# Cross-attention reordered around one key tile at a time, with scores by head in two halves of the array

## The edit

Scores: each pair's matmul becomes two, one for each head, on rows 0 to 50 and 64 to 114 of the array, with 64 columns each and into different banks; the maximum rows stand in both halves. A tile's scores fill two banks of four (two tiles in flight), and one exponential covers both. The maxima keep one buffer of two banks instead of two. Queries, contexts and stacks have three buffers; one set of query rows serves the maxima and the scores, so it is no longer copied, and GpSimd zeroes its maximum rows. Keys are projected 39 tiles ahead, written and read as whole rows of 1601, and evacuated by ScalarE once instead of twice; GpSimd makes the first part. All slots are written out without a loop, with the order of a slot: scores, maximum step, other work, maximum step, values of the tile before.

```diff
+MISC = {-39: ("k", 0), -35: ("k", 1), -34: ("k", 2), -31: ("k", 3), -20: ("v", 0), -14: ("v", 1), -12: ("v", 2),
+        -11: ("v", 3), -4: ("m", 0), -3: ("m", 1), 16: ("o", 0)}
+MAX_AT = {(-18, 0): 0, (-18, 1): 1, (-17, 1): 2, (-16, 0): 3, (-15, 0): 4, (-14, 0): 5, (-14, 1): 6, (-13, 1): 7,
+          (-12, 1): 8, (-11, 0): 9, (-10, 0): 10, (-10, 1): 11, (-9, 1): 12, (-8, 1): 13, (-7, 0): 14, (-6, 0): 15}
+SPLIT_M = -5
+ZERO_Q = -25
+LOADS = {-46: "ctx", -28: "k_write", -27: "q", -26: "k_read"}
...
-        score = [psb(f"score{i}") for i in range(2)]
-        maxps = [ctx.enter_context(nc.psum_tensor(f"maxps{i}", [P, 2, 512], F32)) for i in range(2)]
+        score = ctx.enter_context(nc.psum_tensor("score", [P, 4, 512], F32))
+        maxps = ctx.enter_context(nc.psum_tensor("maxps", [P, 2, 512], F32))
...
-                nc.scalar.activation(kf[j % 2][:, 0:w], bank[:, 0:w], ACT.Identity, bias=bk[:, 0:1])
-                nc.scalar.activation(kparts[:, HI, lo:hi], bank[:, 0:w], ACT.Identity, bias=bk[:, 0:1])\
+                nc.scalar.activation(kf[j % NKF][:, 0:w], bank[:, 0:w], ACT.Identity, bias=bk[:, 0:1])\
                     .then_inc(k_evac, 1)
...
+                    nc.scalar.activation(
+                        probs[tile % NPR][0:n, :],
+                        score[0:n, 2 * (tile % 2):2 * (tile % 2) + 2, :].rearrange("k a c -> k (a c)"),
+                        ACT.Exp).then_inc(exp_done, 1)
...
-                if not (known == 0 and s < 2):
-                    pe.wait_ge(max_red, b * 16 + (s - 1))
+                if not (first and s == 0):
+                    pe.wait_ge(max_red, b * 16 + s)
...
+                for pair in range(NPAIR):
+                    for a in range(2):
+                        rows = slice(64 * a, 64 * a + MROWS + AROWS)
+                        last = nc.tensor.matmul(score[0:n, 2 * u + a, pair * SQ:(pair + 1) * SQ],
+                                                kst[buf][rows, pair, t * P:t * P + n],
+                                                q[buf][rows, pair * P + a * SQ:pair * P + (a + 1) * SQ],
                                                 start=True, stop=True)
-                    last.then_inc(score_ready, 1)
+                last.then_inc(score_ready, 1)
...
+                for pos in range(FIRST, LAST):
+                    score_tile(pos)
+                    maxima(pos, 0)
+                    other(pos)
+                    maxima(pos, 1)
+                    value_tile(pos - 1)
```

More of the change, by code:

```diff
@@ L35 @@
 NCH = 4
-NKST = 2
+NB3 = 3
+NKF = 3
+NPR = 4
 MID, HI, LO = 0, 1, 2
@@ L219, in all_true, with batch_at, misc_at, maxima_at @@
         return eng.value_load(self.keep["flag_i"][0:1, 0:1]) == 1
+MISC = {-39: ("k", 0), -35: ("k", 1), -34: ("k", 2), -31: ("k", 3), -20: ("v", 0), -14: ("v", 1), -12: ("v", 2),
[5 more added lines that the diff above has]
+LOADS = {-46: "ctx", -28: "k_write", -27: "q", -26: "k_read"}
+FIRST = -26
+TILES = NB * KT
+LAST = TILES + 4
+PRIMED = (("k", 0), ("k", 1), ("k", 2), ("k", 3), ("v", 0), ("v", 1))
+def batch_at(pos, off):
+    b = (pos - off) // KT
+    return b if (pos - off) % KT == 0 and 0 <= b < NB else None
+def misc_at(pos):
+    for off, (kind, n) in MISC.items():
+        b = batch_at(pos, off)
+        if b is not None and not (b == 0 and (kind, n) in PRIMED):
+            return kind, b, n
+    return None
+def maxima_at(pos, place):
+    for (off, where), step in MAX_AT.items():
+        b = batch_at(pos, off)
+        if where == place and b is not None:
+            return b, step
+    return None
+def misc_before(pos):
+    for back in range(pos - 1, FIRST - 1, -1):
+        if misc_at(back):
+            return misc_at(back)
+    return "v", 0, 1
 def cross_attention(nc, keep, drams, w, late_in):
@@ L304, in evacuated @@
                 eng.wait_ge(att_done, b * 2 + 2)
[L306 to L323, removed]
         def batches(eng, body):
@@ L346, in load_q @@
                         src = q_scr[a, 2 * j:2 * j + 2].rearrange("s r p n -> (s r) p n")[:, :, bass.ds(b * SQ, SQ)]
-                        sp.dma_start(dst, src).then_inc(qmax_in, 16)
-            def copy_q(p):
-                for a in range(2):
[L351 to L363, removed]
+                        sp.dma_start(dst, src).then_inc(q_in, 16)
@@ L364, in stack_k, with write_k, read_k @@
+            def write_k(b, first):
+                if not first:
+                    sp.wait_ge(kst_in, b * 96)
+                sp.wait_ge(k_split, b * 4 + 4)
+                for a in range(2):
+                    sp.dma_start(k_scr[a, :, :, :, 0:SK].rearrange("s r p n -> (r p) s n"),
+                                 kparts[64 * a:64 * a + 64, :, 0:SK]).then_inc(k_scr_in, 16)
+            def read_k(b, buf):
+                sp.wait_ge(k_scr_in, b * 32 + 32)
                 for j, (s0, s1) in enumerate(K_PARTS):
@@ new lines, in sync_program @@
+                later()
+                for pos in range(FIRST, LAST):
+                    for off, what in LOADS.items():
+                        b = batch_at(pos, off)
+                        if b is None or b == 0 or (what == "ctx" and b < NB3):
+                            continue
+                        if what == "ctx":
+                            sp.wait_ge(v_done, (b - NB3 + 1) * 4)
+                            load_ctx(b, b % NB3)
+                        elif what == "k_write":
+                            write_k(b, False)
+                        elif what == "q":
+                            if b >= NB3:
+                                sp.wait_ge(score_ready, (b - NB3 + 1) * KT)
+                            load_q(b, b % NB3)
+                        else:
+                            if b >= NB3:
+                                sp.wait_ge(score_ready, (b - NB3 + 1) * KT)
+                            else:
+                                sp.wait_ge(ones_in, b + 1)
+                            read_k(b, b % NB3)
@@ L460, in ones, with split_k, zero_q @@
                 pool.wait_ge(ones_in, n + 1)
+            def split_k(b, j, first):
+                lo, hi = CH[j]
+                w = hi - lo
+                part = lambda n: kparts[:, n, lo:hi]
+                f = kf[j % NKF][:, 0:w]
+                if j == 0 and not first:
+                    pool.wait_ge(k_scr_in, b * 32)
+                pool.wait_ge(k_evac, b * 4 + (j + 1))
+                if not isinstance(b, int):
+                    pool.sem_inc(split_begun, 1)
+                nc.gpsimd.tensor_copy(part(HI), f).then_inc(k_chain, 1)
+                pool.wait_ge(k_chain, b * 12 + (3 * j + 1))
+                nc.gpsimd.tensor_tensor(krest[:, 0:w], f, part(HI), ALU.subtract).then_inc(k_chain, 1)
+                nc.gpsimd.tensor_tensor(part(MID), f, part(HI), ALU.subtract).then_inc(k_chain, 1)
+                pool.wait_ge(k_chain, b * 12 + (3 * j + 3))
+                nc.gpsimd.tensor_tensor(part(LO), krest[:, 0:w], part(MID), ALU.subtract).then_inc(k_split, 1)
+            def zero_q(buf, ready, splits):
+                pool.wait_ge(k_split, splits)
+                pool.wait_ge(score_ready, ready)
+                if not isinstance(ready, int):
+                    pool.sem_inc(split_begun, 1)
+                pool.memset(q[buf][0:MROWS, :].bitcast(F32), 0.0)
+                pool.memset(q[buf][64:64 + MROWS, :].bitcast(F32), 0.0).then_inc(q_zero, 1)
             query.gpsimd(pool)
@@ L464, in pool_program @@
             for j in range(NCH):
-                split_k(pool, 0, j)
-            pool.wait_ge(k_split, NCH)
+                split_k(0, j, True)
             pool.wait_ge(query.fmin_done, 1)
             pool.wait_ge(query.fsum_done, 1)
+            pool.wait_ge(query.q_stored[1], 2 * NSLOT * 16)
             ones(1)
+            ones(2)
             with pool.If(query.all_true(pool)):
-                def body(i, r, p, known, s):
-                    if known is None or known + 2 < NB:
-                        for j in range(NCH):
-                            split_k(pool, i + 2, j)
-                iterations(pool, body)
+                splits = NCH
+                for pos in range(FIRST, LAST):
+                    b = batch_at(pos, ZERO_Q)
+                    if b is not None and b >= NB3:
+                        zero_q(b % NB3, (b - NB3 + 1) * KT, splits)
+                        pool.wait_ge(q_zero, b - NB3 + 1)
+                    item = misc_at(pos)
+                    if item and item[0] == "k":
+                        split_k(item[1], item[2], False)
+                        splits = item[1] * NCH + item[2] + 1
             with pool.Else():
                 def body(b, r, half, known):
-                    for j in range(NCH if known != 0 else 0):
-                        split_k(pool, b, j)
+                    if known != 0:
+                        zero_q(0, b * KT, b * NCH)
+                        pool.wait_ge(q_zero, b)
+                        for j in range(NCH):
```

(110 more changed lines are left out.)

296 lines of the change are left out of this document (98 added, 198 removed).

## The program it belongs to

```python
# x: 32 x 64 x 128, ctx: 32 x 1601 x 128, mask: 32 x 64 x 1601 (all true in these inputs), 16 heads of 8
q, k, v = split_heads(layernorm(x) @ Wq.T + bq), split_heads(ctx @ Wk.T + bk), split_heads(ctx @ Wv.T + bv)
scores = einsum('bhqd,bhkd->bhqk', q, k) / sqrt(8)
scores = where(mask, scores, 1e-9)
attn = softmax(scores, axis=-1)
x = x + einsum('bhqk,bhkd->bhqd', attn, v).transpose(...).reshape(...) @ Wo.T + bo
x = x + linear_attention(layernorm(x));  x = x + experts(layernorm(x))
```

## The kernel as it stood

| | |
|---|---|
| time, median of 3 | 1373.49 us (1371.33 to 1376.06) |
| profiled execution, its own time | 1374.71 us |
| its span | 1372.9 us, 38201 instructions |
| TensorE matmul busy | 1213.3 us (88%), 14090 instructions |
| TensorE weight load busy | 851.7 us (62%) |
| VectorE busy | 809.6 us (59%) |
| ScalarE busy | 730.7 us (53%) |
| GpSimd busy | 443.5 us (32%) |
| moved by DMA | 168.53 MB in 132698 packets |

### Profiler output for the unedited kernel

The page is one execution under the profiler, slowest core; times in us unless marked ns, Lnnn a source line. Parts: engine busy times, 40 slices in busy tenths (PEclk is TensorE's granted clock), DMA queues, the critical chain, the costliest instruction groups (busy, mean ns, idle before and its releaser), DMA issues. The chain is left out here.

```text
span 1372.9 us, 38201 instructions
## 1 busy us (share of the span) xinstructions
PE 1213.3 (88%) x14090; PEld 851.7 (62%) x14090; DVE 809.6 (59%) x1437; ACT 730.7 (53%) x1343; POOL 443.5 (32%) x499
## 2 busy tenths in 40 slices
PE   4475998999999999999999999999987579999997
PEld 2143666666666666666666666666665366777775
DVE  8563665666666766667666666666727974111115
ACT  2342665666666666666666666666664213333332
POOL 4440333433444334443334433333317521000001
PEclk7697999999999999999999999999998678999999
DMA  5686877787877878778888778887500000000000
GB/s 197 127 208 155 159 145 155 159 169 173 169 157 166 174 178 166 152 158 169 183 160 166 162 152 165 181 164 162 117 26 10 0 1 1 23 24 16 15 16 31
DMA packets 132698, 168.53 MB, mean 123 GB/s; under 512 B 39456, under 2 KB 123296, under 8 KB 132512
## 3 DMA queue, kind: packets, MB, share of 16 engines
q1 hardware_dynamic: 132640, 167.77, 57.8%
HBM read 117.88 MB, written 43.54 MB: 118 GB/s over the span
## 5 line engine op out<-in xcount | busy, mean ns | idle before, releaser
L562 DVE TENSOR_REDUCE mx<-maxps 128x1 f32<-128x802 f32 (+1 forms) x512 | 497.4, 988 | 214.5 <-PE maxps L725 208.2
L526 ACT ACTIVATE probs<-score 128x512 f32<-128x512 f32 (+1 forms) x832 | 451.1, 596 | 260.1 <-PE score L747 256.8
L725 PE MATMUL maxps<-kst,qmax 112*128 112x401 bf16 (+1 forms) x1024 | 253.5, 341 | 78.6 <-DMA kst<-k_scr 55.8
L448 POOL TENSOR_TENSOR krest<-kf,kparts 128x400 f32<-128x400 f32 (+1 forms) x128 | 119.9, 936 | 577.6 <-ACT kparts L502 577.4
L765 PE MATMUL pvps<-probs,v 128*32 128x128 f32 x6656 | 271.4, 281 | 0.1
L747 PEld LDWEIGHTS score<-qsc,kst 112*128 112x128 bf16 (+1 forms) x3328 | 223.4, 100 | 69.7 <-issue 4.1
L747 PE MATMUL score<-qsc,kst 112*128 112x128 bf16 (+1 forms) x3328 | 263.1, 221 | 0.8 <-ACT qsc L508 0.4
L725 PEld LDWEIGHTS maxps<-kst,qmax 112*128 112x128 bf16 x1024 | 87.6, 99 | 176.7 <-issue 113.0
L765 PEld LDWEIGHTS pvps<-probs,v 128*32 128x32 f32 x6656 | 158.0, 110 | 44.2 <-issue 2.1
L1298 ACT ACTIVATE hT<-ps_up 128x512 f32<-128x512 f32 x128 | 76.0, 597 | 139.2 <-PE ps_up L1413 139.1
L1364 DVE SCALAR_TENSOR_TENSOR acc<-ps_dn,swe,acc 128x128 f32<-128x128 f32 x128 | 36.0, 344 | 171.9 <-PE ps_dn L1402 154.3
(11 more groups left out here) (160 smaller groups left out, 739.2 us busy)
## 6 DMA issues: line engine op xcount, KB each, us to landing
kst<-k_scr SPq DMA_DIRECT2D x192, 200.2 KB, 5.6
kst<-k_scr SPq DMA_DIRECT2D x192, 200.0 KB, 5.1
ctxT<-in_ctxT SPq DMA_DIRECT2D x32, 800.5 KB, 7.6
k_scr<-kparts SPq DMA_DIRECT2D x64, 300.4 KB, 7.9
k_scr<-kparts SPq DMA_DIRECT2D x64, 300.0 KB, 3.7
qsc<-qmax SPq DMA_DIRECT2D x64, 96.0 KB, 6.1
kst<-in_mask SPq DMA_DIRECT2D x1, 3202.0 KB, 14.0
qmax<-q_scr SPq DMA_DIRECT2D x192, 16.0 KB, 3.6
```

The source lines that it names most:

```text
L448: nc.gpsimd.tensor_tensor(krest[j % 2][:, 0:w], kf[j % 2][:, 0:w], kparts[:, HI, lo:hi], ALU.subtract)\
L526: nc.scalar.activation(probs[(t + p) % 2][0:n, h * 512:h * 512 + 512], score[h][0:n, :], ACT.Exp).then_inc(exp_done, 1)
L562: nc.vector.tensor_reduce(mx2[:, s // 8, s % 8:s % 8 + 1], maxps[s % 2][:, :, 0:MCH[2 * (s // 8)][1]], AX.XY, ALU.max).then_inc(max_red, 1)
L725: last = nc.tensor.matmul(maxps[s % 2][:, c, 0:w], qmax[p][0:ROWS, pair * P:(pair + 1) * P], kst[kb][0:ROWS, pair, lo:lo + w], start=True, ...
```

## Forecast, written ahead of the run

It took TensorE to set the pace in the long stretch: net +0.55 us a batch, +17 us over 31 batches, plus 5 for the first steps, less 10 from early key waits, made 1386 us, range 1330 to 1435.

## Measured

Change in run time: +17.9%.

The change makes the kernel slower: 1620.14 us (median of 4 runs, 1617.34 to 1623.4) against 1374.22, a ratio of 1.1793 with a 95% interval of 1.1761 to 1.1825. The forecast was 1386 us.

The account below looks back on a forecast made before the run.

Parts of the forecast that it names:

- The wait for the stacks: TensorE's wait for key stacks to land in the long stretch, 1.25 us a batch, was to go away through earlier loading.
- The loop: TensorE's idle at the turn of the batch loop was to vanish with the code written out, saving 0.6 us a batch.
- The score tile: Scores on TensorE: a tile in two array halves was to take 0.44 us instead of 0.54, saving 1.3 us a batch.
- The single buffer of the maxima: Maximum steps, without a second buffer, follow only every 1.6 us, so TensorE was to wait 3.7 us more a batch.
- the sum of these terms: Long stretch: gains and losses together were to make each batch 0.55 us longer, +17 us over 31 batches.
- slower: The outcome of the whole kernel given chance 0.50, against 0.41 for faster and 0.09 for the same.
- The start: Sixteen first steps, with no scores to hide behind, were to cost 5 us; longer early key waits give back 10.

## Afterwards

### Why the prediction was wrong

**The main cause of the slowdown is the burst in which the stacks of keys are now read, once a batch, as a whole: some 18 us (17.1 to 19.3) on full transfer engines.** The first maximum step of every batch from the fourth on begins 0.9 to 1.4 us after the last packet of its stack, so the end of the burst sets the length of a batch. TensorE loses time under the burst in two ways: in nine of the 14 batches between 400 and 900 us it waits at that step, 4.2 to 6.6 us, and in six it stops inside a group for 2.2 to 4.4 us, while a block of its code, which no longer stands in a loop, is on its way. In all 14 its clock then runs at half for 6.8 to 10.2 us. With the reads narrowed to 128 columns, and nothing else changed, a batch took 28.9 us instead of 35.1; before the change it was 29.2. With the reads of full size sent to another place in memory, where the same bytes went in some 9.6 us, and without a wait for them, the kernel took 1429.33 us: the number of bytes read is not the cause by itself.

How the 249 us divide, by runs, in this order of taking things away:

- 70 us, 2.2 us a batch, go when the wait for the stacks goes alone: with the reads sent into a buffer that nobody reads, and nothing else changed, the scores took 1053.6 us from first to last instead of 1123.7.
- about 129 us, 4.0 us a batch, go when the burst goes too (1053.6 to 924.6 us with the narrow reads). With burst and fetches, but no wait, TensorE still stood 44.6 us inside groups in 500 us, 2.9 us a batch, and had a mean clock of 0.94; without the burst it stood 0 us there, at 1.00. An estimate from the same trace: TensorE was busy for 58 us of its 65 us at half clock, which loses about 29 us, 1.9 us a batch; and its waits for reductions were 2.3 us a batch instead of 3.0. That makes 4.1 us, so nothing of size is left over, though the parts were not taken away one by one.
- 59 us are the start: the first score came at 145.1 us instead of 86.2.
- against that, with the burst gone the scores took 8.5 us less than before the change (933.1 to 924.6).

The two ways lie largely one under the other: where TensorE stops for code, it has less left to wait for the stack. So the shares hold for this order only. A run in which the reads were issued earlier lost the whole wait for the stacks and kept the stops inside groups; it took 1639.04 us, no less than the 1620, but there a slower split of the maxima came in the way. No run took the late code away and kept the burst.

Point by point:

**The wait for the stacks, 1.25 us a batch, was to go away "since stacks are loaded a whole batch earlier".** This is the step that failed most: the wait rose to 51.8 us in 14 batches, 3.7 us a batch. Loading ahead was read from the order of the code, and the traffic was not timed. The reads for a batch can start only when an older batch has scored its last tile and freed the buffer, and they stand behind six query loads. In one batch, TensorE and then the transfers:

```profile
650.29 0.45 PE L765 MATMUL score<-q,kst 51*65 51x64 bf16 x16
...
678.21 0.82 PE L745 MATMUL maxps<-kst,q 115*128 115x400 bf16 x2 [1.71 <-issue]
```

```profile
650.78 6.14 SPq L362 DMA_DIRECT2D q<-q_scr  x6
657.33 3.95 SPq L379 DMA_DIRECT2D kst<-k_scr  x6
```

The packets of this stack run from 658.7 to 677.0 us, and the step that needs it begins at 678.21, 27.9 us after the last scores of the older batch. By the order of the code nine slots lie between the two, about 20 us at 28.9 us for 13 slots (an estimate). So the stack comes some 8 us too late, however TensorE spends them. Before the change the stacks came in two halves of 1.23 MB, in about 7.5 us each.

**The loop, given up for a gain of 0.6 us a batch.** This sign was wrong: the loop was worth having. The old loop of two batches ran with no fetch at all from 400 to 900 us; the old kernel with TensorE's program written out, and nothing else changed, took 1405.54 us instead of 1377.52. There, with bursts of half the size, no group was interrupted; the waits for half stacks grew from 22.9 to 34.5 us in 500 us, and half clock from 6.8 to 39.5. Behind the long burst, stops inside groups came on top. The forecast had no term for late code or for half clock.

The Trainium skill, "Runtime: NRT & Kernel Launch", section "Instruction fetch mechanics", says that an engine's sequencer refills its instructions in blocks of 16 KiB over its own queue: the trace agrees, with 134 packets of 16384 B. It also says that crossing a block is mostly hidden, and that kernels prefer unrolling. The first holds here in straight code without the burst (66 blocks in 500 us, no group interrupted) and fails behind it for six blocks of 53. On the second the runs differ: the old kernel was 28 us slower written out, and with the narrow reads straight code was 24 us faster than a loop of six batches (one run each).

**The score tile, taken as 0.44 us, a gain of 1.3 us a batch.** It measured 0.34 us instead of 0.54, so it saved 2.6 us a batch. The Trainium skill, "TensorEngine Tiling (Array Packing)", section "Key Properties", says that tiles load weights and multiply independently; the trace agrees: of sixteen half matmuls two start within 3 to 4 ns of each other, and the pairs about 29 ns apart, where the whole matmuls of before started 55 ns apart.

**The single buffer of the maxima, a loss of 3.7 us a batch.** This was about right: with the narrow reads TensorE waited 52.7 us for reductions in 500 us, which at 28.9 us a batch is 3.0 us.

So without the burst the batch became 0.3 us shorter, where the sum of these terms had it 0.55 us longer. That "slower" was given the largest chance, 0.50, and came true is luck: the sum had only gains from the transfers and the code, and 5 us for the start, and the loss came from just these three.

**The start, a loss of 5 us, with 10 won back in the early batches.** The first score came 58.9 us later, read here from the two traces alone; what the early batches won back was not separated. The first maximum step began at 70.05 us instead of 55.55. TensorE's waits ahead of the first score, in the kernel after:

```profile
70.05 0.83 PE L745 MATMUL maxps<-kst,q 115*128 115x400 bf16 x2 [15.25 <-DMA kst<-k_scr]
...
92.26 1.70 PE L723 MATMUL misc<-ctxT,wk 128*128 128x400 f32 x2 [9.72 <-ACT kf L528]
102.35 2.07 PE L730 MATMUL misc<-wv,ctxT 128*128 128x128 f32 x8 [7.72 <-ACT kf L528]
...
132.22 0.82 PE L745 MATMUL maxps<-kst,q 115*128 115x400 bf16 x2 [14.45 <-DMA kst<-k_scr]
```

GpSimd explains the middle two. Its timeline after, then before:

```profile
76.19 11.13 POOL L451 MEMSET kst<- 67x6528 f32 x2 [34.41 <-DMA q_scr<-kst]
88.06 0.52 POOL L465 CAST kparts<-kf 128x400 bf16<-128x400 f32 x1 [0.75 <-POOL kst L451]
```

```profile
61.74 0.94 POOL L448 TENSOR_TENSOR krest<-kf,kparts 128x400 f32<-128x400 f32 x1 [10.08 <-ACT kparts L502]
```

The parts of the queries now lie in the second stack buffer, so GpSimd must wait until they are stored before it can prepare that buffer, and the split of batch 1 starts at 88.06 instead of 61.74 us. No run tested the start by itself.

### What to carry to other kernels

Before counting a load as hidden because it is issued early in the program, time its whole ring: what frees its buffer, what is issued ahead of it, how long its bytes take when they go out together, and when the first reader comes (here 28 us against some 20 that the order of the code gave). Writing a loop out adds code fetches that share the transfer engines with the data; check the instruction queue's row, and look for stalls inside groups of one instruction, which no semaphore explains. A gain on the busiest engine (here 2.6 us a batch in the scores) is worth little when the stage's margin lies in the transfers.

### What the runs showed of the hardware

- A loop of two batches, about 6 code blocks of 16 KB (50 fetches in the 16.6 batches of 500 us when written out, 3 a batch), ran with no fetch; a loop of six batches, at 53 fetches in 14.2 batches some 22 blocks, was fetched again in each pass (143 fetches in all). At two of its turns TensorE stopped for 4.4 and 4.8 us even with the narrow reads.
- Reads of stacks into the core's own memory in packets of 3202 B ran at 2.46 MB in some 18.5 us (133 GB/s, 359 ns a packet), in packets of 1600 or 1602 B at 1.23 MB in some 7.5 us (165 GB/s, 148 ns a packet). The long rows were the slower ones; all traffic together made 144 to 151 GB/s in four bursts of the long rows and 167 to 187 in four of the short ones. Length of the rows, size of the burst and the traffic beside it were not separated. The same long reads into another memory took some 9.6 us (161 ns a packet), and one stop of 1.5 us inside a group was left.
- During an idle of 3.3 to 6.6 us, or within 1.3 us of its end, whether it was a wait for a stack or a stop for code, the clock went to half for 6.8 to 10.2 us, once a batch: 113 us of the 500 from 400 to 900 us after the change, 7 us before. In the old kernel written out, nine idles of 1.9 to 3.1 us were followed by 3.4 or 6.8 us of it, and others as long by none.
